# A routed expert layer on one core: the order of block loads and stores, the form of the top-2 choice, and the order of the last chunk

## The diff under test

SyncE's queue: the store of block b-2 follows the load of block b+3, where it was the store of block b. The two best experts are found by a maximum and the lowest index of it, twice, in place of all 8 x 8 comparisons; the steps of routing are spread differently over the steps of the shared layer, and the splits of chunks 1 and 2 are made one step earlier. At the end the last turn back stands ahead of the last two steps' second layers, which go by output block, and the last output block is finished and stored in two halves. The rows are blanked out of the first output block, 2 KB at a time, not out of a buffer of their own, 1 KB at a time.

```diff
@@ sync
-                sp.dma_start(rows[h].rearrange("(n p) c -> p n c", p=P),
-                             blank[:].unsqueeze(1).broadcast_to([P, HNB * BT, C])).then_inc(blanked, 16)
+                sp.dma_start(rows[h].rearrange("(n p r) c -> p n (r c)", p=P, r=2),
+                             out_sb[:, 0].unsqueeze(1).broadcast_to([P, HNB * BT // 2, T])).then_inc(blanked, 16)
...
             for b in range(NB):
                 if b + XB - 1 < NB:
                     load_rows(b + XB - 1)
-                store_rows(b)
-            for k in range(CH):
+                if b >= 2:
+                    store_rows(b - 2)
+            store_rows(NB - 2)
+            store_rows(NB - 1)
+            for k in range(CH - 1):
                 for o in range(KC):
                     sp.wait_ge(out_done, KC * k + o + 1)
                     sp.dma_start(out[k, :, o], out_sb[:, o]).then_inc(stored, 16)
-            sp.wait_ge(stored, 16 * KC * CH)
+            for j, (o, toks) in enumerate(LAST):
+                sp.wait_ge(out_done, KC * (CH - 1) + j + 1)
+                sp.dma_start(out[CH - 1, :, o, toks], out_sb[:, o, toks]).then_inc(stored, 16)
+            sp.wait_ge(stored, 16 * (KC * (CH - 1) + len(LAST)))
@@ tensor
-            second_layer(G_ALL - 2)
-            second_layer(G_ALL - 1)
             turn_back(CH - 1)
+            for o in range(KC):
+                for g in range(G_ALL - 2, G_ALL):
+                    second_layer(g, [o])
@@ scalar (and x2_low on vector likewise)
-                if k == SU - 1:
+                if k == SU - 2:
                     x2_split(1)
-                if k == 2 * SU - 1:
+                if k == 2 * SU - 2:
                     x2_split(2)
@@ vector
-            def ranks(h, part):
-                n = HT // 2
-                full = [P, n, E, E]
...
-                V.tensor_tensor(above[:], other, own, ALU.is_gt)
-                step(V.tensor_tensor(tie[:], other, own, ALU.is_equal))
-                step(V.tensor_tensor(tie[:], tie[:], earlier_sb.unsqueeze(1).broadcast_to(full), ALU.mult))
-                step(V.tensor_tensor(above[:], above[:], tie[:], ALU.add))
-                step(V.tensor_reduce(rank[:, ts, :], above[:], AX.X, ALU.add))
+            def top(h, j):
+                full = [P, HT, E]
...
+                step(V.tensor_reduce(best[:], sel[:], AX.X, ALU.max))
+                step(V.tensor_tensor(same[:], sel[:], best[:].unsqueeze(2).broadcast_to(full), ALU.is_equal))
+                step(V.tensor_tensor(same[:], same[:], order[:].unsqueeze(1).broadcast_to(full), ALU.mult))
+                step(V.tensor_reduce(first[:], same[:], AX.X, ALU.max))
+                step(V.tensor_tensor(is_top[j][:], same[:], first[:].unsqueeze(2).broadcast_to(full), ALU.is_equal))
+                if j + 1 < TOP_K:
+                    step(V.scalar_tensor_tensor(out=sel[:], in0=is_top[j][:], scalar=-LARGE, in1=sel[:],
+                                                op0=ALU.mult, op1=ALU.add))
...
                 if k == HC:
-                    ranks(0, 0)
+                    top(0, 0)
+                    top(0, 1)
...
                 if k == HC:
                     shared_result(0)
-                    ranks(0, 1)
...
-                    ranks(1, 0)
+                    top(1, 0)
                 if g == GA + 1:
-                    ranks(1, 1)
+                    top(1, 1)
...
                 if g == GA + 4:
                     places(1)
+                if g == GA + 5:
+                    slots(1)
...
-            shared_result(CH - 1)
-            result(CH - 1)
+            k = CH - 1
+            for o in range(KC):
+                dve.wait_ge(back_mm, KC * k + o + 1)
+                V.scalar_tensor_tensor(out=x2[:, k, o], in0=x2_ps[o][:], scalar=OUT_SCALE, in1=x2[:, k, o],
+                                       op0=ALU.mult, op1=ALU.add).then_inc(turned_in, 1)
+            dve.wait_ge(stored, 16 * KC * k)
+            for j, (o, toks) in enumerate(LAST):
+                dve.wait_ge(turned_in, o + 1)
+                dve.wait_ge(last_done, 2 * (o + 1))
+                V.scalar_tensor_tensor(out=out_sb[:, o, toks], in0=out_ps[o][:, toks], scalar=OUT_SCALE,
+                                       in1=x2[:, k, o, toks], op0=ALU.mult, op1=ALU.add).then_inc(out_done, 1)
```

More of the change, by code:

```diff
@@ L50 @@
 GATE_EPS = 1e-9
+LARGE = 3e38
 L0_SCALE = 1.0 / C ** 0.5
@@ L131, in cond_resid_kernel @@
         tiny = sb("tiny", [P, 1])
-        blank = sb("blank", [P, C])
         ident = sb("ident", [P, P])
@@ L138, in cond_resid_kernel @@
         score = sb("score", [P, HT, E])
[L139 to L142, removed]
+        sel = sb("sel", [P, HT, E])
+        same = sb("same", [P, HT, E])
+        best, first = sb("best", [P, HT]), sb("first", [P, HT])
+        is_top = [sb(f"is_top{j}", [P, HT, E]) for j in range(TOP_K)]
+        s_top = [sb(f"s_top{j}", [P, HT]) for j in range(TOP_K)]
+        order = sb("order", [P, E])
         chosen = sb("chosen", [P, HT, E])
-        s_sel = sb("s_sel", [P, HT, E])
-        comb = sb("comb", [P, HT, E])
         denom, denom2, recip, gate_d, gate_f = (sb(n, [P, HT]) for n in ("denom", "denom2", "recip", "gate_d", "gate_f"))
@@ L211, in cond_resid_kernel @@
         silu_done, hid_done, hi_done, lo_done = (sem(n) for n in ("silu_done", "hid_done", "hi_done", "lo_done"))
+        last_done, turned_in = sem("last_done"), sem("turned_in")
         second_done, shared_done = sem("second_done"), sem("shared_done")
@@ L221, in cond_resid_kernel @@
         back_mm, out_done = sem("back_mm"), sem("out_done")
+        LAST = [(o, slice(0, T)) for o in range(KC - 1)] + [(KC - 1, slice(0, T // 2)), (KC - 1, slice(T // 2, T))]
         MIX_AT = {21: 0, 22: 1, 23: 2, 24: 3, 25: 4, 27: 5, 30: 6}
@@ L409, in first_layer, with second_layer @@
                     mm.then_inc(b_done if m else a_done, 1)
-            def second_layer(g):
+            def second_layer(g, blocks=range(KC)):
                 k, u = divmod(g, SU)
@@ L418, in second_layer @@
                 pe.wait_ge(hi_done, g + 1)
-                for o in range(KC):
+                for o in blocks:
                     high(out_ps[o][:], w2_hi[:, u, cols[o]], w2_lo[:, u, cols[o]], hid_hi[:, r, :], u == 0)
@@ L422, in second_layer @@
                     mm = low(out_ps[o][:], w2_hi[:, u, cols[o]], hid_lo[:, r, :], u == SU - 1)
-                mm.then_inc(second_done, 1)
+                mm.then_inc(second_done if len(blocks) == KC else last_done, 1)
             def turn_rows(b):
@@ L776, in gates @@
-            def gates(h):
[L777 to L781, removed]
+            def top(h, j):
+                full = [P, HT, E]
+                if j == 0:
+                    dve.wait_ge(score_done, h + 1)
+                    step(V.tensor_tensor(sel[:], score[:], bias_sb.unsqueeze(1).broadcast_to(full), ALU.add))
+                step(V.tensor_reduce(best[:], sel[:], AX.X, ALU.max))
[6 more added lines that the diff above has]
+                                                op0=ALU.mult, op1=ALU.add))
@@ new lines, in gates @@
+            def gates(h):
+                V.tensor_tensor(chosen[:], is_top[0][:], is_top[1][:], ALU.add).then_inc(chosen_done, 1)
+                for j in range(TOP_K):
+                    step(V.tensor_tensor(picked[:], is_top[j][:], score[:], ALU.mult))
+                    step(V.tensor_reduce(s_top[j][:], picked[:], AX.X, ALU.add))
+                step(V.tensor_tensor(denom[:], s_top[0][:], s_top[1][:], ALU.add))
+                V.tensor_scalar(gate_d[:], denom[:], GATE_EPS, 1.0 / TOP_K, ALU.is_le, ALU.mult)
@@ L782, in gates @@
                 step(V.tensor_scalar(denom2[:], denom[:], GATE_EPS, None, ALU.add))
-                step(V.tensor_scalar(gate_d[:], denom[:], GATE_EPS, 1.0 / TOP_K, ALU.is_le, ALU.mult))
                 step(V.reciprocal(recip[:], denom2[:]))
@@ L786, in gates @@
                                             op0=ALU.is_gt, op1=ALU.mult))
-                step(V.tensor_tensor(comb[:], s_sel[:], gate_f[:].unsqueeze(2).broadcast_to(full), ALU.mult))
-                step(V.tensor_tensor(comb[:], comb[:], gate_d[:].unsqueeze(2).broadcast_to(full), ALU.add))
                 for j in range(TOP_K):
-                    step(V.scalar_tensor_tensor(out=picked[:], in0=rank[:], scalar=float(j), in1=comb[:],
-                                                op0=ALU.is_equal, op1=ALU.mult))
-                    step(V.tensor_reduce(gate[h][j][:], picked[:], AX.X, ALU.add))
+                    step(V.tensor_tensor(gate[h][j][:], s_top[j][:], gate_f[:], ALU.mult))
+                    step(V.tensor_tensor(gate[h][j][:], gate[h][j][:], gate_d[:], ALU.add))
             def take_counts(h):
@@ L814, in places, with slots @@
                 step(V.tensor_tensor(slot_of[:], slot_of[:], slot_base[:].unsqueeze(1).broadcast_to([P, HT, E]), ALU.add))
+            def slots(h):
                 for j in range(TOP_K):
```

(8 more changed lines are left out.)

## The computation

```python
ys = cond * scale                                    # layer 0, B = 16, S = 256, C = 256
d = rsqrt(einsum('bi,io->bo', ys * ys, w0 * w0) + 1e-8)
x = x + einsum('bsi,io->bso', x * ys[:, None, :], w0) * d[:, None, :]

shared_out = (silu(x @ sw1.T) * (x @ sw3.T)) @ sw2.T          # layer 1
s = sigmoid(x @ router_w.T + t_bias)                 # N x 8
_, topk_idx = top_k(s + router_bias, 2)              # ties: the lowest index first
s_sel = take_along_axis(s, topk_idx, axis=1)
denom = sum(s_sel)
gates = where(denom > 1e-9, s_sel / (denom + 1e-9), 0.5)
routed_out = sum over the two experts of gate * (gelu(x @ rw1[e].T) @ rw2[e].T)
x = x + (shared_out + routed_out) / 3
```

## The kernel as it stood

| | |
|---|---|
| median of three runs | 382.51 us |
| the profiled execution: own time, span of the core | 384.66 us, 382.9 us |
| busy: TensorE, VectorE, ScalarE, GpSimd | 299.3, 244.2, 174.5, 155.2 us |
| mean granted TensorE clock | 0.944 |
| turns of blocks (L435), first to last start | 160.0 to 311.8 us |
| load of a block (`xs_hi<-rows`), 256 KB, issue to landing | 3.3 us (median of 24) |
| store of a block (`y_rows<-hid`), 256 KB, issue to landing | 2.2 us (median of 46) |
| DMA share in the stage, 40 slices of 9.6 us | 0.3 to 0.7 |

### Its profile

How to read it: one execution, slowest core, us unless ns; L and a number is a source line. 1 busy time by engine, 2 the same in 40 slices (tenths; PEclk the granted TensorE clock), 3 DMA queues, 4 the chain that set the end, 5 groups by cost and what they waited for, 6 DMA issues and landing times. The chain is left out here.

```text
span 382.9 us, 5548 instructions
## 1 busy us (share of the span) xinstructions
PE 299.3 (78%) x1705; PEld 248.3 (65%) x1705; DVE 244.2 (64%) x523; ACT 174.5 (46%) x334; POOL 155.2 (41%) x160
## 2 busy tenths in 40 slices
PE   8899794697958799967665866678666769898995
PEld 7577573475836578756555756567556667686784
DVE  5987879648587754355453444446555665867885
ACT  4875751223522232356664655446555564323220
POOL 5464410111877777775000000643334423673740
PEclk9999998679999999999999898968989899999998
DMA  7937999000222353267555354765677653464532
GB/s 277 414 123 257 365 350 343 3 0 7 91 97 96 110 185 125 101 184 249 174 180 167 112 180 149 211 203 164 195 219 220 192 175 103 145 211 143 153 92 110
DMA packets 48188, 65.81 MB, mean 172 GB/s; under 512 B 4256, under 2 KB 39712, under 8 KB 48160
## 3 DMA queue, kind: packets, MB, share of 16 engines
q1 hardware_dynamic: 41728, 48.50, 38.5%
q0 software_dynamic: 6144, 16.79, 13.9%
q10 hardware_dynamic: 288, 0.16, 0.1%
HBM read 28.74 MB, written 36.70 MB: 171 GB/s over the span
## 5 line engine op out<-in xcount | busy, mean ns | idle before, releaser
L1028 POOL DMA_INDIRECT rows<-x2T,slot_u x64 | 64.3, 1005 | 27.7 <-issue 19.1
L861 DVE TENSOR_TENSOR x_lo<-turn_ps,x_hi 128x512 fp32r<-128x512 f32 x46 | 31.8, 690 | 44.6 <-ACT x_hi L619 44.4
L293 PE MATMUL first_ps<-x_hi,ws_hi 128*128 128x512 f32 x128 | 52.2, 408 | 8.0 <-DVE hid L830 6.1
L298 PE MATMUL first_ps<-x_lo,ws_hi 128*128 128x512 f32 x128 | 50.8, 397 | 3.7 <-DVE x_lo L746 3.7
L611 ACT ACTIVATE hid_hi<-hid 128x512 fp32r<-128x512 f32 x32 | 20.2, 631 | 72.7 <-DVE hid L830 72.7
L619 ACT ACTIVATE x_hi<-turn_ps 128x512 fp32r<-128x512 f32 x46 | 27.4, 597 | 56.0 <-PE turn_ps L435 56.0
L294 PE MATMUL first_ps<-x_hi,ws_lo 128*128 128x512 f32 x128 | 50.5, 395 | 0.0
L1036 POOL DMA_INDIRECT w_sb<-y_rows,slot_u x16 | 15.3, 956 | 83.3 <-DMA y_rows<-hid 70.1
L435 PE MATMUL turn_ps<-ident,xs_hi 128*128 128x128 f32 x96 | 18.0, 320 | 26.8 <-DMA xs_hi<-rows 26.8
L293 PEld LDWEIGHTS first_ps<-x_hi,ws_hi 128*128 128x128 f32 x128 | 24.4, 190 | 15.8 <-DVE hid L830 8.7
L830 DVE TENSOR_TENSOR hid<-hid,first_ps 128x512 f32<-128x512 f32 x32 | 21.8, 680 | 18.5 <-PE first_ps L298 11.6
(11 more groups left out here) (149 smaller groups left out, 766.0 us busy)
## 6 DMA issues: line engine op xcount, KB each, us to landing
rows<-blank SPq DMA_DIRECT2D x2, 5888.0 KB, 29.2
y_rows<-hid SPq DMA_DIRECT2D x46, 256.0 KB, 2.2
xs_hi<-rows SPq DMA_DIRECT2D x24, 256.0 KB, 3.3
xs_lo<-rows SPq DMA_DIRECT2D x22, 256.0 KB, 2.9
out_dram<-out_sb SPq DMA_DIRECT2D x16, 256.0 KB, 2.2
x<-in_x_dram SPq DMA_DIRECT2D x7, 512.0 KB, 8.3
x<-in_w_dram SPq DMA_DIRECT2D x3, 512.0 KB, 9.8
x2T<-in_w_dram SPq DMA_DIRECT2D x3, 512.0 KB, 11.0
```

The source lines that it names most:

```text
L293: mmul(out_ap, hi_l, hi_r, start=start, stop=False)
L298: return mmul(out_ap, hi_l, lo_r, start=False, stop=stop)
L861: V.tensor_tensor(xg_lo[b % 2], xg_ps[b % 2], f32(xg_hi[b % 2]), ALU.subtract).then_inc(xg_lo_done, 1)
L1028: G.indirect_dma_start(rows[h], bass.IndirectOffsetOnAxis(ap=slot_u[h][j][:, at:at + 1], axis=0), x2T[h][:, at, :], None).then_inc(scatter ...
```

## Timing with the edit

Change in run time: -15.7%.

| | before | after |
|---|---|---|
| median | 382.72 us (four runs) | 321.69 us (four runs) |
| ratio, 95% interval | | 0.843 (0.837 to 0.849) |
| the profiled execution: own time, span | 384.66, 382.9 us | 323.12, 321.3 us |
| busy: TensorE, VectorE | 299.3, 244.2 us | 290.2, 230.3 us |
| TensorE busy of the span | 78% | 90% |

What follows compares the result with a forecast made beforehand. The prediction took the expert stage to be held up by loads queued behind stores that wait for results, leaving TensorE idle 48.9 us. Its sum was 382.5 - 37 (stage) - 2 (routing) + 1 (end) = about 345 us, range 335 to 358.

Steps and rivals of the forecast that it cites:

- the forecast of 37: Whole expert stage: 46 blocks at 2.5 us on average, 115 us in all, about 37 us less.
- the pair that the prediction read: Expert stage before: two blocks took 6.0 us, from a turn at 222.44 to 228.45, with nearly 3 us of load latency.
- The mechanism of the expert stage: Load of block b+4 stands behind block b's store; moved two blocks earlier, its buffer is free and its latency leaves the loop.
- The size of that term: Expert stage: 2.1 us of TensorE work a block, 2.5 us on average with mixing and traffic, about 37 us less.
- an allowance for waits between engines and for transfers: Expert stage: of 48.9 us of TensorE idle time, some 12 us was expected to remain.
- Routing: Routing: shorter operations save some 8 us of VectorE, but TensorE is near its limit there, so 2 us counted.
- The end: End of kernel: TensorE waits for the last mixing ahead of the last twelve matmuls, about 1 us worse.
- The buffer of zeros and the blanking: Filling the buffer of zeros and writing it: off the path, no time counted.
- The rival, that the transfer engines bound the loads: Loads issued earlier land no earlier; only routing and end remain, about 381 us; chance of within 2%: 0.03.

## Looking back

### Why the kernel became 61 us faster, and where the forecast of 37 went wrong

The main cause is the order of SyncE's queue. Before, the load of block b+4 was issued only after the store of block b, which waits for block b's result. Compute, store issue, load issue and load latency thus made a loop for every two blocks, 6.0 us in the pair that the prediction read and 6.7 on average (the turns of 46 blocks start between 160.0 and 311.8 us), and TensorE idled 48.1 us for loads. With the store two blocks further back and nothing else changed, the kernel took 334.0 us where it took 384.4 (ratio 0.870, 0.861 to 0.878), and the expert stage 111.0 us where it took 164.9. Nearly all of the rest came from the cheaper and differently spread routing, about 11 us, while the new end cost 1 to 3 us in the traces.

**The mechanism of the expert stage: right.** The prediction said that the load stood behind a store that waits for a result, that its buffer would be free, and that its latency would leave the loop. The trace after has a load issued 4.6 us ahead of its turn and no wait, where it had 2.9 us and a wait. A kernel with the store only one block back had 123.4 us for the stage, between 164.9 and 111.0, as a loop shared by three blocks gives, not by two. On how a load gets held: the Trainium skill, page DMA: Bandwidth & Descriptors, section Anatomy of one DMA — SWDGE (gpsimd) path, says that the DMA engines do not wait on semaphores, and that the wait happens on the sequencer that issues the transfer. This case's traces agree: with the transfers only 0.61 busy, a load went out at 225.59 us right behind the store at 225.19, and in the stage SyncE's stores waited 131.7 us for results while its loads waited 2.6 us for a free buffer.

**The size of that term: the step that failed first.** The prediction gave the stage 2.5 us a block and 37 us of gain; it shrank by 51.6 us and takes 2.2 us a block. Its floor of 2.1 us of TensorE work a block was right (95.9 us busy for 46 blocks). Two other terms were wrong:
- It took 12 us of idle time to remain, as an allowance for waits between engines and for transfers. It was 6.6 us (102.5 us less 95.9 busy), 42.7 less than before.
- It counted only idle time and held TensorE's busy time fixed. That fell from 104.2 to 95.9 us in the stage for the same matmuls, since the granted clock went from 0.92 to 1.00 as the waits of 1 to 3 us ahead of each turn went. The Trainium skill, page TensorE: Matmul & The Clock Gate, section HAM oscillation — how this bites in real kernels, describes a loop whose waits for transfers let the clock fall each time. The traces here agree in part: the stage has 0.92 with the waits and 1.00 without, but before, TensorE waited for a load 36 times and the clock was below 0.7 in only seven of 51 stretches of 3 us. The clock is not a cause by its own: with matmuls that compute nothing put into those waits it was 0.99 and the kernel took 0.993 of its time, as the loop still set the period. Its share counts only once the wait is gone, and 8.3 us is what one pair of traces gives; in another trace of the unchanged stage, at a clock of 0.96, TensorE was busy 4.6 us less than in the trace before.

**Routing: the second step that failed.** The prediction said that 8 us of VectorE were saved, but that TensorE was near its limit there, and counted 2 us. The saving was right: ahead of the stage VectorE is busy 104.8 us where it was 113.8. With the routing alone changed the part ahead of the expert stage took 144.4 us where it took 155.0, 10.6 us less, and the kernel about 11 us less (373.4 beside 384.4, without an interval). The share of busy time was an average: ahead of the expert stage TensorE was busy 83% of the time (129.2 of 155.0 us), but it stood still just where VectorE was at routing, 5.4 us at once for `xs_lo` in chunk 6 and 5.9 us, in three waits, for `hid` in the steps of the second half. Ahead of `xs_lo` and of two of the three a rank block of about 3.7 us stood in VectorE's queue, ahead of the third the computing of places, and TensorE waited for what came behind it. After, the waits for `xs_lo` and `hid` are 2.0 and 0.8 us. The granted clock, 0.67 from 60 to 80 us before, is 0.83 after. Of the whole change's 13.0 us, 10.8 are idle time of TensorE and 2.2 are busy time. With the routing alone 10.6 of the 13.0 came; the other 2.4, for the earlier splits and the clock together, are no more than two traces with equal code up to there differ by (142.1 and 144.5 us).

**The end: right in sign and mechanism in the traces, its size not settled.** The prediction gave 1 us for TensorE's wait for the last mixing. The matmuls wait 2.0 us there (the weight loads 2.45), and the end is 2.7 us longer in the trace after, as the last matmuls begin at half clock behind the wait. With only the end changed in the old kernel the wait is as long, the clock stays full and the end is 1.2 us longer; that kernel was 1.2% slower (0.7 to 1.8) by the ratio and 2.1 us by the medians. With only the end put back in the new kernel nothing was gained (323.6 us, ratio 0.844 where the whole change has 0.843). The two traces of the new end differ by the clock; what it costs in the kernel's time stays open.

**The buffer of zeros and the blanking: off the path, as forecast, by all that was run.** The kernel with the queue order alone changed kept the old blanking and had the whole gain of the stage. The blanking alone wasn't tried.

**The rival, that the transfer engines bound the loads, fell.** They moved 283 GB/s in the stage after where it was 185, at a share of 0.89, and at most 0.6 us of TensorE's idle time ended with a load.

In sum, by the spans: 13.0 for what is ahead of the stage, 51.6 for the stage, less 0.2 and 2.7, is 61.6 of 61.6 us (the 51.6 are known to some 4 us, as the unchanged stage took 160.3 us in another trace and 164.9 in this one). The forecast had 2 + 37 - 1 = 38.

### What to carry to other kernels

In a queue that one engine issues in program order, look at what each load stands behind, not only at what it waits for itself: a store that waits for a result makes the load wait for the compute, and the number of blocks in the loop follows from how far back the store stands. Where such waits go, count the idle time and also the busy time at the lower clock, for in this kernel part of it came back with them. And an engine with 64% of busy time can still be the one that is waited for: read which operand the busy engine waits for in the very microseconds in which the other one has a long block of work in its queue.

### What the runs showed of the hardware

The granted clock is not the same from run to run for the same instructions. Two kernels with equal code up to there had 0.93 and 0.51 from 90 to 95 us, and reached the last silu ahead of the experts at 142.1 and 144.5 us. For that reason a change worth 1% of this kernel can't be read from the span of one trace, but must be read from the stretch that it changes, or from many runs.

It also fell at the end of the kernel after, to 0.50 from 313 to 315 us, behind a wait of 2.0 us of the matmuls and 2.45 us of the weight loads (the last matmuls then followed each other at 0.42 us until 315.6). In the old kernel with the new end it stayed at 1.00 behind the same wait, 2.0 and 2.41 us long. So the length of this wait alone didn't decide it.
